# Attention: one turn of the split maxima into 48 partitions, a turn of 36 columns of the sums, division by pairs of groups

### Which function is being tuned?

```python
attention = einsum('bhtd,bhkd->bhtk', q / sqrt(8), k)
attention = where(causal, attention, -inf)
x = einsum('bhtk,bhkd->bhtd', softmax(attention), v)
out = einsum('bte,fe->btf', x.transpose(0, 2, 1, 3).reshape(B, T, E), out_proj_weight)
```

### Which lines change?

The three parts of the maxima of all four query tiles are laid side by side, so that one matmul against the identity turns all 48 columns into 48 partitions of 128 tokens; ScalarE then copies 48x128 instead of 12x512, and the DMA into the stack moves the same bytes. The turn of the sums is no longer a transpose of each 128x128 block: it is an ordinary f32 matmul with the same block as weights and 36 columns of the identity (four heads, nine rows each) as the moving side. Two groups' results lie next to each other in bank 3, beside the maxima, and VectorE divides both in one go every second step.

```diff
-        max_parts = at("max_parts", [P, BT, 3, 4], BF16)
-        max_rows = at("max_rows", [3 * 4, SEQ], BF16)
+        max_parts = at("max_parts", [P, 3, 4, BT], BF16)
+        max_rows = at("max_rows", [3 * 4 * BT, P], BF16)
...
-        o_rec = at("o_rec", [P, BT, 4])
+        o_rec = at("o_rec", [P, BT, 8])
...
+        o_turned = banks[:, 3, P:P + 8 * BT * (D1 + 1)].rearrange("p (t h r) -> p t h r", t=BT, h=8)
...
             def stage_m(st):
-                if st.t > 3 or run:
-                    pe.wait_ge(at_o_read, st.count(st.t - 3, 1) if st.t > 3 else GROUPS)
+                if st.t > 1 or run:
+                    pe.wait_ge(at_max_rows, st.count(st.t - 1, 1))
+                if st.t > 4 or run:
+                    pe.wait_ge(at_o_read, st.pairs(max(st.t - 3, 0) // 2))
                 pe.wait_ge(at_max_split, st.count(st.t, 1))
-                for qt in range(BT):
-                    ins = pe.matmul(banks[0:3 * 4, 3, qt * P:(qt + 1) * P], max_parts[:, qt, :, :].rearrange("p n h -> p (n h)"),
-                                    identb, start=True, stop=True)
-                ins.then_inc(at_max_turned, 1)
+                pe.matmul(banks[0:3 * 4 * BT, 3, 0:P], max_parts.rearrange("p n h t -> p (n h t)"),
+                          identb, start=True, stop=True).then_inc(at_max_turned, 1)
...
             def stage_o(st):
+                k = (st.t - 3) % 2
                 if st.has["M"]:
                     pe.wait_ge(at_max_rows, st.count(st.t, 1))
-                else:
-                    pe.wait_ge(at_o_read, st.count(st.t - 3, 1))
+                if k == 0 and (st.t > 3 or run):
+                    pe.wait_ge(at_o_read, st.pairs((st.t - 3) // 2))
                 pe.wait_ge(at_oT_copied, st.count(st.t - 2, 1))
+                wanted = C["ident"].rearrange("p (e r) -> p e r", e=4)[:, :, 0:D1 + 1]
                 for qt in range(BT):
-                    ins = pe.transpose(banks[:, 3, qt * P:(qt + 1) * P], o_T[:, qt * P:(qt + 1) * P], C["ident"])
+                    ins = pe.matmul(o_turned[:, qt, 4 * k:4 * k + 4, :], o_T[:, qt * P:(qt + 1) * P], wanted, start=True, stop=True)
                 ins.then_inc(at_o_back, 1)
...
# VectorE
-                dve.reciprocal(o_rec, o[:, :, :, D1]).then_inc(at_reciprocal, 1)
+                dve.reciprocal(o_rec, o_turned[:, :, :, D1]).then_inc(at_reciprocal, 1)
...
-                                  o[:, :, :, 0:D1], bcast(o_rec.unsqueeze(3), (P, BT, 4, D1)), ALU.mult).then_inc(at_o_read, 1)
+                                  o_turned[:, :, :, 0:D1], bcast(o_rec.unsqueeze(3), (P, BT, 8, D1)), ALU.mult).then_inc(at_o_read, 1)
...
-                if st.has["O"]:
+                if st.has["O"] and (st.t - 3) % 2 == 1:
                     stage_o(st)
...
# ScalarE
-                act.activation(max_rows, banks[0:3 * 4, 3, :], ACT.Copy).then_inc(at_max_rows, 1)
+                act.activation(max_rows, banks[0:3 * 4 * BT, 3, 0:P], ACT.Copy).then_inc(at_max_rows, 1)
```

More of the change, by code:

```diff
@@ L1027, in build @@
         v_now = at("v_now", [P, 4, BT, 4, D1 + 1])
-        neg_max = at("neg_max", [P, 2, BT, 4])
-        max_rest = at("max_rest", [P, BT, 4])
-        max_parts = at("max_parts", [P, BT, 3, 4], BF16)
-        max_rows = at("max_rows", [3 * 4, SEQ], BF16)
+        neg_max = at("neg_max", [P, 2, 4, BT])
+        max_rest = at("max_rest", [P, 4, BT])
+        max_parts = at("max_parts", [P, 3, 4, BT], BF16)
+        max_rows = at("max_rows", [3 * 4 * BT, P], BF16)
         o_T = at("o_T", [P, SEQ])
-        o_rec = at("o_rec", [P, BT, 4])
+        o_rec = at("o_rec", [P, BT, 8])
         oT = at("oT", [P, 2, SEQ])
@@ L1131, in count, with pairs @@
                 return known if self.turn is None else known + self.turn * (4 * rate)
+            def pairs(self, of_run):
+                known = of_run + GROUPS // 2 * self.run
+                return known if self.turn is None else known + self.turn * 2
         def all_steps(eng, run):
@@ L1233, in attend_gpsimd @@
                     rest = neg_max[:, (t - 1) % 2, :, :]
-                    pool.tensor_copy(max_parts[:, :, 0, :], rest).then_inc(at_own, 1)
+                    pool.tensor_copy(max_parts[:, 0, :, :], rest).then_inc(at_own, 1)
                     pool.wait_ge(at_own, st.count(made + 1, OWN))
-                    pool.tensor_tensor(max_rest, rest, max_parts[:, :, 0, :], ALU.subtract).then_inc(at_own, 1)
+                    pool.tensor_tensor(max_rest, rest, max_parts[:, 0, :, :], ALU.subtract).then_inc(at_own, 1)
                     pool.wait_ge(at_own, st.count(made + 2, OWN))
-                    pool.tensor_copy(max_parts[:, :, 1, :], max_rest).then_inc(at_own, 1)
+                    pool.tensor_copy(max_parts[:, 1, :, :], max_rest).then_inc(at_own, 1)
                     pool.wait_ge(at_own, st.count(made + 3, OWN))
-                    pool.tensor_tensor(max_rest, max_rest, max_parts[:, :, 1, :], ALU.subtract).then_inc(at_own, 1)
+                    pool.tensor_tensor(max_rest, max_rest, max_parts[:, 1, :, :], ALU.subtract).then_inc(at_own, 1)
                     pool.wait_ge(at_own, st.count(made + 4, OWN))
-                    pool.tensor_copy(max_parts[:, :, 2, :], max_rest).then_inc(at_max_split, 1)
+                    pool.tensor_copy(max_parts[:, 2, :, :], max_rest).then_inc(at_max_split, 1)
                 if 3 <= t < GROUPS - 1:
@@ L1413, in project_out @@
                 if b == 0:
-                    pe.wait_ge(at_o_read, GROUPS * (run + 1))
+                    pe.wait_ge(at_o_read, GROUPS // 2 * (run + 1))
                 if b >= 2:
@@ L1474, in stage_a @@
                         dve.wait_ge(at_max_split, st.count(st.t - 1, 1) if st.t > 1 else GROUPS)
-                    dve.tensor_reduce(neg_max[:, st.t % 2, qt, first:first + heads],
+                    dve.tensor_reduce(neg_max[:, st.t % 2, first:first + heads, qt],
                                       banks[:, bank, 0:heads * length].rearrange("p (g l) -> p g l", g=heads),
@@ L1481, in stage_o @@
                 t = st.t - 3
+                pair = t // 2
                 dve.wait_ge(at_o_back, st.count(t + 1, 1))
-                if t > 0 or run:
-                    dve.wait_ge(at_o_read, st.count(t, 1))
-                o = banks[:, 3, :].rearrange("p (t h r) -> p t h r", t=BT, h=4)
-                dve.reciprocal(o_rec, o[:, :, :, D1]).then_inc(at_reciprocal, 1)
-                dve.wait_ge(at_reciprocal, st.count(t + 1, 1))
+                if pair > 0 or run:
+                    dve.wait_ge(at_o_read, st.pairs(pair))
+                dve.reciprocal(o_rec, o_turned[:, :, :, D1]).then_inc(at_reciprocal, 1)
+                dve.wait_ge(at_reciprocal, st.pairs(pair + 1))
                 tiles = slice(BT * (t // 4), BT * (t // 4) + BT) if st.turn is None else bass.ds(BT * (t // 4 + st.turn), BT)
-                dve.tensor_tensor(o_tok[:, tiles, 4 * (t % 4) * D1:(4 * (t % 4) + 4) * D1].rearrange("p t (h e) -> p t h e", e=D1),
-                                  o[:, :, :, 0:D1], bcast(o_rec.unsqueeze(3), (P, BT, 4, D1)), ALU.mult).then_inc(at_o_read, 1)
+                dve.tensor_tensor(o_tok[:, tiles, 8 * (pair % 2) * D1:(8 * (pair % 2) + 8) * D1].rearrange("p t (h e) -> p t h e", e=D1),
+                                  o_turned[:, :, :, 0:D1], bcast(o_rec.unsqueeze(3), (P, BT, 8, D1)), ALU.mult).then_inc(at_o_read, 1)
             dve.memset(banks[:, 7, :], 0.0).then_inc(at_sums_zero, 1)
```

### What did one profiled run look like?

One profiled execution on the slowest core, in us unless ns is written; L12 is line 12 of the kernel. 1 busy time (PEld: TensorE's weight loads), 2 busy tenths in 40 slices (PEclk: granted clock), 3 DMA queues, 4 the chain that ended last, 5 costly groups with the idle time before them and its releaser, 6 DMA issues.

```text
span 1052.6 us, 19028 instructions
## 1 busy us (share of the span) xinstructions
PE 782.4 (74%) x6304; PEld 521.6 (50%) x6305; DVE 653.0 (62%) x1135; ACT 446.7 (42%) x954; POOL 310.3 (29%) x450
## 2 busy tenths in 40 slices
PE   3868877245078997999976556879744799999985
PEld 3446544242078974555545336756433565555442
DVE  3612566857324356888854642455796978888678
ACT  3212222240044634777765103342244127777753
POOL 2511544327601013543101471176511111111001
PEclk9889999658579896999985777985675959999998
DMA  9943000003613325332100014221420552222001
GB/s 335 320 134 121 18 15 11 9 16 135 204 41 98 72 80 108 81 79 67 37 1 1 28 50 140 69 61 27 123 61 15 179 133 57 54 56 52 2 1 40
DMA packets 72305, 82.42 MB, mean 78 GB/s; under 512 B 9664, under 2 KB 55872, under 8 KB 72000
## 3 DMA queue, kind: packets, MB, share of 16 engines
q1 hardware_dynamic: 64736, 64.22, 21.3%
q0 software_dynamic: 7520, 17.58, 5.7%
HBM read 47.30 MB, written 34.08 MB: 77 GB/s over the span
## 4 chain that ended last, share of the span: by engine, by line
PE 50%; DVE 18%; issue 10%; POOL 8%; ACT 7%; DMA 4%; SPq 2%; ACTq 1%; DVEq 0%; POOLq 0%
POOL rows_in L803 7%; PE banks L1360 7%; PE banks L1311 5%; PE banks L1684 4%; PE banks L1283 3%; PE banks L1691 3%; PE banks L628 2%; PE banks L889 2%; PE banks L2126 2%; PE banks L1390 2%; ACT arena L1564 2%; PE banks L373 2%; PE banks L1827 2%; PE banks L1820 2%; PE banks L1288 2%
## 5 line engine op out<-in xcount | busy, mean ns | idle before, releaser
L1475 DVE TENSOR_REDUCE arena<-banks 128x1 f32<-128x384 f32 (+3 forms) x352 | 207.5, 636 | 48.9 <-PE banks L1291 45.8
L1564 ACT ACTIVATE arena<-banks 128x512 f32<-128x512 f32 x320 | 178.1, 596 | 77.3 <-PE banks L1333 76.7
L1283 PE MATMUL banks<-arena 56*128 56x384 bf16 (+3 forms) x512 | 131.0, 321 | 2.9 <-DVE arena L1475 1.2
L1311 PE MATMUL banks<-arena 56*128 56x384 bf16 (+3 forms) x512 | 118.9, 304 | 13.1 <-DMA arena<-arena 6.8
L803 POOL DMA_INDIRECT rows_in<-xn,slots x80 | 83.0, 1038 | 79.1 <-DVE slots L756 39.6
L1288 PE MATMUL banks<-masks 64*128 64x128 bf16 (+2 forms) x352 | 90.4, 257 | 0.0
L813 POOL DMA_INDIRECT arena<-rows_out,slots x80 | 81.8, 1023 | 22.3 <-issue 22.0
L1360 PE MATMUL banks<-arena 128*9 128x512 f32 (+3 forms) x1024 | 86.8, 434 | 0.0
L1333 PE MATMUL banks<-masks 64*128 64x256 bf16 (+1 forms) x320 | 79.6, 249 | 0.0
L1311 PEld LDWEIGHTS banks<-arena 56*128 56x128 bf16 x512 | 38.8, 94 | 77.5 <-ACT arena L1564 54.1
L1291 PE MATMUL banks<-masks 64*128 64x64 bf16 (+2 forms) x352 | 73.9, 210 | 0.0
(11 more groups left out here) (291 smaller groups left out, 1757.3 us busy)
## 6 DMA issues: line engine op xcount, KB each, us to landing
arena<-q_rows SPq DMA_DIRECT2D x32, 224.0 KB
arena<-k_rows SPq DMA_DIRECT2D x32, 224.0 KB
rows_out<-arena POOLq DMA_DIRECT2D x22, 256.0 KB, 3.1
arena<-in_L_ffn_W SPq DMA_DIRECT2D x16, 256.0 KB, 3.3
rows_in<-zeros SPq DMA_DIRECT2D x1, 3072.0 KB, 18.3
q_rows<-arena SPq DMA_DIRECT2D x8, 384.0 KB, 2.4
k_rows<-arena SPq DMA_DIRECT2D x8, 384.0 KB, 3.6
arena<-rows_in SPq DMA_DIRECT2D x12, 256.0 KB, 3.1
```

The lines of the kernel that those rows point to most:

```text
L1283: pe.matmul(banks[:, bank, g * length:(g + 1) * length], stack_q[rows_at, h, qt * P:(qt + 1) * P], stack_k[rows_at, h, 0:length], start=(g ...
L1311: pe.matmul(banks[:, bank, col:col + SEQ - kt * P], stack_k[rows_at, h, kt * P:(kt + 1) * P], stack_q[rows_at, h, kt * P:SEQ], start=start ...
L1475: dve.tensor_reduce(neg_max[:, st.t % 2, qt, first:first + heads], banks[:, bank, 0:heads * length].rearrange("p (g l) -> p g l", g=heads) ...
L1564: act.activation(to, scores, ACT.Exp).then_inc(at_exp, 1)
```

### How fast was the old version?

| what | value |
|---|---|
| median of three runs | 1052.77 us (1051.01 to 1054.93) |
| the profiled execution's own time | 1054.25 us |
| its span | 1052.6 us |
| busy: PE, PEld, DVE, ACT, POOL | 782.4, 521.6, 653.0, 446.7, 310.3 us |
| 900 to 920 us: PE, PEld, DVE, ACT busy | 19.66, 10.46, 16.06, 15.01 us of 20.00 us |
| granted clock in that stretch | 1.00 |
| granted clock over the span | 0.837 |

### What was expected?

The prediction took TensorE's chain of waits to bound the attention loop, with the turn of the sums bound by loads: 1052.8 + 11 (sums) - 2 (maxima) = 1062 us, range 1047 to 1070 us.

### Faster or slower?

Change in run time: +1.7%.

| what | before | after |
|---|---|---|
| median | 1053.51 us (1051.01 to 1054.93, 4 runs) | 1071.84 us (1069.88 to 1073.38, 4 runs) |
| ratio to before | | 1.0166, 95% interval 1.0138 to 1.0194 |
| span of the profiled execution | 1052.6 us | 1071.7 us |
| busy PE, PEld | 782.4, 521.6 us | 793.4, 538.6 us |
| busy DVE, ACT | 653.0, 446.7 us | 650.6, 437.2 us |

The kernel became slower by 1.66%, which is 17.5 us of the time before; the two medians lie 18.3 us apart. TensorE's loads and multiplies grew by 17.0 and 11.0 us, while VectorE and ScalarE do less. In the kernel after, the turn of the maxima is line 1360, the turn of the sums L1399, the division L1496 and L1499; the key-side scores are L1317, the query-side scores L1289, the values L1366, the exponentials L1573 and the copy of the sums L1580.

The account below looks back on a forecast made before the run.

Parts of the forecast that it names:

- TensorE sets the pace and the turn lies whole on the chain: Steady attention loop: waits run over TensorE's multiplies for most of each 8.4 us step, including the sums' turn, 0.66 us.
- the turn is bound by its loads and not by its columns: Turn of the sums: eight f32 loads 0.11 us apart, 0.88 us, plus a short last multiply, about 1.0 us.
- The size of this term: Turn of the sums: 0.35 to 0.4 us more in some 30 of 32 groups, +11 us.
- The 2 us that the maxima were to give back: Turn of the maxima, ahead of the wait for ScalarE: 0 to -0.1 us a group, -2 us in all.
- the division by pairs costs nothing: VectorE's division of two groups every second step: not on the chain, 0 us, with a little more waiting.
- The strongest way to the other side: Sums' turn falls to about 0.35 us, maxima's 0.15 us count: 13 us less, 1039 us; faster by over 0.5%: 0.16.

### Why was the prediction right in its direction and too small in its size?

The main cause is the turn of the sums as an ordinary f32 matmul. It loads each 128x128 block twice where the transpose loaded it once: eight loads in 0.97 us instead of four in 0.42 us, and 1.08 us on the chain of waits (the sequence of work that sets the time) instead of 0.66 us. Exchanging the transposes for f32 matmuls in the kernel before, with all 128 columns and nothing else touched, took 1.0192 times as long (interval 1.0163 to 1.0221), as much as the whole change with its 1.0166 (1.0138 to 1.0194). Turning the sums in bf16, with four loads, brought the kernel after back to 0.9987 of before (0.9962 to 1.0012).

The prediction, point by point, where a step is the work of one group in the attention loop:

- That TensorE sets the pace and the turn lies whole on the chain was right for the longer turn: its 0.42 us come back as 0.42 us in a step (8.37 to 8.79 us, when the division stays in every group). A turn of only 0.27 us, in bf16, leaves the chain (last paragraph of this section).
- That the turn is bound by its loads and not by its columns was right. Eight f32 loads took 0.97 us with 36 columns as with 128; the first load shows 0.19 us, so seven gaps share the rest, (0.97 - 0.19) / 7 = 0.11 us each. The width of the loaded block counts, and not the number of loads alone: at the sums over values eight f32 loads of blocks with 9 columns took 0.12 us together. The Trainium skill, in "TensorE: Matmul & The Clock Gate", section "LDWEIGHTS (loading the stationary operand)", says that a load's time goes with the columns of the loaded block, at columns / 1.2 in ns; for 128 columns that makes 107 ns, an estimate from this formula of the Trainium skill. The trace agrees with its 0.11 us from one f32 load of a matmul to the next; the loads of the transposes, of which the first shows 0.14 us, follow each other faster, at (0.42 - 0.14) / 3 = 0.09 us.
- The size of this term was too small. The forecast had 0.35 to 0.4 us in some 30 groups, 11 us; 0.42 us in 32 groups are 13.4 us. The forecast took eight times the gap of 0.11 us, 0.88 us, where the first load adds its 0.19 us and the eight take 0.97 us.
- The 2 us that the maxima were to give back did not come. With the maxima alone changed the kernel took 1.0014 times as long (0.999 to 1.0037) and its step stayed at 8.36 us. Their turn became 0.15 us shorter (0.39 to 0.24 us), and the wait for the exponential behind it 0.15 us longer (0.17 to 0.32 us).
- That the division by pairs costs nothing failed. The argument was that VectorE is not on the chain, so that a little more waiting in every second step is free; but already in the kernel before TensorE's next scores waited 0.26 us for VectorE once a step. With two groups at once VectorE needs 0.85 us instead of 0.61 us from the division to the next maxima, and such a step is 0.25 us longer at this place; the step without a division is 0.09 us shorter. That makes 0.08 us a step in the mean, 2.4 us in the 30 steps between the turns. The late turn is not the reason: turned in bf16, where VectorE does not wait for the turn, the place takes the same 2.36 and 2.02 us. The times don't resolve this cost; the steps of the trace do (8.87 us by pairs, 8.79 us group by group).
- Not foreseen at all: layer 1's last turn took 1.92 us in the profiled execution, 0.84 us more than the 1.08 us of the turns in the loop. The granted clock was 0.50, the level of 1.2 GHz, from 553 to 556 us; TensorE had sat idle for 3.08 us ahead of it, waiting for ScalarE. Before the change it had sat idle for 3.17 us there, the granted clock was 0.68 in the mean from 544 to 546 us, and the turn took 0.64 us. That the change brought this is not shown: the same turn took 1.05 us at a mean granted clock of 0.54 with the maxima alone changed, with its four transposes kept, and 1.24 us at 0.81 with the division put back to every group.

The sum from the rows is 13.4 + 2.4 + 0.8 = 16.6 us. From the first to the last turn of the two layers the traces show 16.3 us more; the times show 17.5 us by the ratio and 18.3 us by the medians, and no run says where the last 1 to 2 us lie. The forecast was 9 us, and the time lies 2 us above the range. What failed are three terms of the sum, the loads as its main mechanism being right: the turn was put at 11 us and measured 13.4 us, the maxima were put at -2 us and measured nothing, and the pairs were put at nothing and measured 2.4 us, because TensorE was waiting for VectorE after all. These are 6.8 of the some 9 us that the forecast lacked.

The strongest way to the other side, in which the turn follows its columns and saves 13 us, did not come about, and would have brought less. The bf16 turn of 0.27 us is shorter than the 0.35 us of that case, and 0.39 us shorter than the transposes. It shortens a step without division by 0.15 us (8.37 to 8.22 us), and 0.09 us of these are the missing division. A step with the double division would take 8.37 + 0.25 = 8.62 us with the transposes' turn and took 8.54 us. So the short turn itself is worth some 0.06 to 0.08 us a step, since ScalarE's exponential then ends the wait.

### What carries over to other kernels?

An f32 transpose and an f32 matmul against the identity compute the same and are not the same work: count the loads of each block in the profile before replacing one with the other, for fewer moving columns help little where loads set the pace (0.08 us of 1.16 us here). A stage that shrinks ahead of a wait for another engine gave nothing here, and a stage that grew on the chain cost in full. Before an engine's work is batched over two steps, look in the profile for waits of the others on that engine: here it was late in one of the two. Compare neighbouring steps, since their mean hides it.

### What did the runs show of the hardware?

Four loads of 128x128 took 0.97 us / 2 = 0.49 us as half of an f32 turn of eight, 0.42 us as f32 transposes and 0.17 us in bf16, all at a granted clock of 1.00. At a granted clock of 0.50 the f32 turn's eight loads took 1.78 us instead of 0.97 us. After its first load of 96 ns a bf16 load starts about every (0.17 - 0.096) / 3 = 0.025 us, against 0.11 us in f32. The Trainium skill, in "TensorE: Matmul & The Clock Gate", section "Weight-path perf modes — Fast Weight Load (FWL) and DoubleRow", says that blocks of 128 columns in other types than FP32 load by a faster path, measured at about 2 times; the trace agrees in the direction, and its factor here, from f32 to bf16, is 0.11 / 0.025, about 4.
